# Mask products, one-hots and second bias of the first experts: 32 rows deep, or 128 with zeros

### What is the reference?

```python
logits = xf @ router_w.T + router_b
idx = jnp.argmax(logits, axis=-1)
w1t = jnp.take(W1, idx, axis=0)                                       # E=32, D=256, H=64
h = jnp.einsum('nd,ndh->nh', xf, w1t) + jnp.take(b1, idx, axis=0)
h = jax.nn.relu(h)
w2t = jnp.take(W2, idx, axis=0)
out = jnp.einsum('nh,nhd->nd', h, w2t) + jnp.take(b2, idx, axis=0)
out = jax.nn.relu(out)
```

### Which lines change?

The four tiles get all 128 partitions, and `hot` 128 columns. The rows beyond the 32 experts hold zeros: in `other` and `hot` they come out of the identity and of the comparison with the counting row, in `ones` from the turned one-hot. In `nots` they are -1, and meet zeros of `other`. `b2` has to be cleared by VectorE before the DMA writes its first 32 rows, and SP's queue waits for that.

```diff
-        b2 = sb("mo_b2", [E0, D], F32)
+        b2 = sb("mo_b2", [P, D], F32)
-        other = sb("mo_other", [E0, E0, H0], BF16)
+        other = sb("mo_other", [P, E0, H0], BF16)
-        hot = sb("mo_hot", [P, 2, E0], BF16)
-        nots = sb("mo_nots", [E0, PT], BF16)
-        ones = sb("mo_ones", [E0, PT], F32)
+        hot = sb("mo_hot", [P, 2, P], BF16)
+        nots = sb("mo_nots", [P, PT], BF16)
+        ones = sb("mo_ones", [P, PT], F32)
...
-            sp.dma_start(b2[:], a["L0_ffn_b2"]).then_inc(w_in, 16)
+            sp.wait_ge(b2_cleared, 1)
+            sp.dma_start(b2[0:E0, :], a["L0_ffn_b2"]).then_inc(w_in, 16)
...
-                    act.activation(nots[:, 0:n * P], p.bank[1][0:E0, P:P + n * P], ACT.Copy, bias=-1.0)
-                    act.activation(ones[:, 0:n * P], p.bank[1][0:E0, P:P + n * P], ACT.Copy).then_inc(hot_ready, 1)
+                    act.activation(nots[:, 0:n * P], p.bank[1][:, P:P + n * P], ACT.Copy, bias=-1.0)
+                    act.activation(ones[:, 0:n * P], p.bank[1][:, P:P + n * P], ACT.Copy).then_inc(hot_ready, 1)
...
-                        ins = pe.matmul(p.bank[1][0:E0, P + u * P:P + (u + 1) * P], hot[:, u, :], identb[:], start=True, stop=True)
+                        ins = pe.matmul(p.bank[1][:, P + u * P:P + (u + 1) * P], hot[:, u, :], identb[:], start=True, stop=True)
...
+            dve.memset(b2[:], 0.0).then_inc(b2_cleared, 1)
             dve.memset(rows[:, WIDTH // 2:WIDTH - COLS1[0], :], 0.0).then_inc(cleared, 1)
...
-            dve.tensor_scalar(other[:], spread(p.ident[0:E0, 0:E0], 2, [E0, E0, H0]), BIG, None, ALU.mult).then_inc(other_ready, 1)
+            dve.tensor_scalar(other[:], spread(p.ident[:, 0:E0], 2, [P, E0, H0]), BIG, None, ALU.mult).then_inc(other_ready, 1)
...
-                dve.tensor_tensor(hot[:, 0:n, :], spread(expert[:, 0:n], 2, [P, n, E0]),
-                                  spread(p.count[:, 0:E0], 1, [P, n, E0]), ALU.is_equal).then_inc(chosen, 1)
+                dve.tensor_tensor(hot[:, 0:n, :], spread(expert[:, 0:n], 2, [P, n, P]),
+                                  spread(p.count[:], 1, [P, n, P]), ALU.is_equal).then_inc(chosen, 1)
```

More of the change, by code:

```diff
@@ L678, in attention @@
             p.sem(f"gat_t_{x}") for x in ("at", "window", "idx", "rows", "scores", "p", "done", "steps", "begin"))
-        w_in, set_in, set_turned, set_ready, other_ready = (p.sem(f"mo_{x}") for x in ("w_in", "set_in", "set_turned", "set_ready", "other_ready"))
+        w_in, set_in, set_turned, set_ready, other_ready, b2_cleared = (
+            p.sem(f"mo_{x}") for x in ("w_in", "set_in", "set_turned", "set_ready", "other_ready", "b2_cleared"))
         W_LOADS = 5
```

### Where does the old version spend its time?

How to read it: one execution, slowest core, us unless ns; L and a number is a source line. 1 busy time by engine, 2 the same in 40 slices (tenths; PEclk the granted TensorE clock), 3 DMA queues, 4 the chain that set the end, 5 groups by cost and what they waited for, 6 DMA issues and landing times. The chain is left out here.

```text
span 3088.3 us, 39156 instructions
## 1 busy us (share of the span) xinstructions
PE 2609.3 (84%) x9508; PEld 1678.3 (54%) x9508; DVE 1777.8 (58%) x4151; ACT 907.5 (29%) x1799; POOL 1949.8 (63%) x1892
## 2 busy tenths in 40 slices
PE   4527999999999999999979971999999999940397
PEld 3415656665666666665545630666666666630165
DVE  5767555655556566656644005665555545454688
ACT  2212333333333333333223330333333333300321
POOL 6377645565567777877770007777777777777255
PEclk9857999999999999999999995999999999965699
DMA  7563544445444555555542237555556455443332
GB/s 250 114 185 88 147 135 141 130 142 153 146 138 141 155 164 154 151 154 153 159 139 82 76 131 247 149 155 158 148 152 187 140 150 150 142 123 102 113 126 70
DMA packets 257283, 443.01 MB, mean 143 GB/s; under 512 B 51178, under 2 KB 148066, under 8 KB 257186
## 3 DMA queue, kind: packets, MB, share of 16 engines
q0 software_dynamic: 84608, 232.41, 28.5%
q1 hardware_dynamic: 136626, 176.53, 16.7%
q10 hardware_dynamic: 35952, 33.04, 3.1%
HBM read 275.36 MB, written 166.45 MB: 143 GB/s over the span
## 5 line engine op out<-in xcount | busy, mean ns | idle before, releaser
L810 POOL DMA_INDIRECT gat_rows<-h_table,idx x799 | 902.3, 1129 | 421.4 <-issue 231.4
L1441 POOL DMA_INDIRECT rel_rows<-transformed,rel_idx x799 | 757.2, 948 | 476.1 <-issue 469.2
L1054 PE MATMUL bank<-tr_wr,tr_xt 128*128 128x512 f32 x1568 | 727.4, 603 | 38.1 <-ACT tr_row L903 33.2
L1054 PEld LDWEIGHTS bank<-tr_wr,tr_xt 128*128 128x128 f32 x1568 | 294.6, 192 | 329.8 <-issue 278.3
L1019 PE MATMUL bank<-mo_xt,mo_w 128*128 128x256 f32 (+1 forms) x1600 | 431.9, 393 | 15.1 <-ACT mo_ht L894 13.5
L903 ACT ACTIVATE tr_row<-bank 128x512 f32<-128x512 f32 x392 | 233.9, 598 | 674.8 <-PE bank L1054 660.0
L1496 PE MATMUL bank<-ex_xt,ex_w 128*128 128x512 f32 x896 | 420.6, 596 | 8.4 <-ACT ex_ht L1572 6.9
L1637 DVE SCALAR_TENSOR_TENSOR bank<-rel_rows,rel_now,bank 128x256 f32<-128x256 f32 x823 | 403.1, 490 | 40.3
L1505 PE MATMUL bank<-ex_w,ex_ht 128*128 128x256 f32 x1792 | 421.4, 380 | 0.0
L1505 PEld LDWEIGHTS bank<-ex_w,ex_ht 128*128 128x128 f32 x1792 | 341.4, 191 | 130.0 <-issue 93.8
L1037 PE MATMUL bank<-mo_w,mo_ht 128*128 128x256 f32 x1568 | 369.4, 381 | 4.3 <-ACT mo_ht L894 4.3
(11 more groups left out here) (295 smaller groups left out, 2240.6 us busy)
## 6 DMA issues: line engine op xcount, KB each, us to landing
transformed<-tr_row SPq DMA_DIRECT2D x392, 256.0 KB, 2.2
ys<-ex_y ACTq DMA_DIRECT2D x224, 128.0 KB, 2.0
gat_rows<-h_table,idx POOLq DMA_INDIRECT x799, 2.9
rel_rows<-transformed,rel_idx POOLq DMA_INDIRECT x799
ex_w<-L_ffn_W SPq DMA_DIRECT2D x16, 512.0 KB, 11.1
ff_ye<-ys SPq DMA_DIRECT2D x14, 512.0 KB, 7.4
h_table<-hrow SPq DMA_DIRECT2D x49, 132.0 KB, 2.5
records<-xa SPq DMA_DIRECT2D x49, 132.0 KB
```

Source lines behind the costliest of these rows:

```text
L810: pool.indirect_dma_start(out=rows[:, column(u, j), :], out_offset=None, in_=p.h_table[:], in_offset=bass.IndirectOffsetOnAxis(ap=idx[u][: ...
L1054: ins = pe.matmul(p.bank[6 + c % 2][:], xt2[:, k, u * P:(u + 1) * P], wr[:, k, m * CW:(m + 1) * CW], start=(k == 0), stop=(k == KD - 1))
L1441: pool.indirect_dma_start(out=rows[:, column(u, j), :], out_offset=None, in_=p.transformed[:], in_offset=bass.IndirectOffsetOnAxis(ap=idx[ ...
```

### How fast was the old version?

| | us |
|---|---|
| median of 3 runs | 3080.68 |
| span of the profiled execution | 3088.3 |
| PE busy | 2609.3 (84%) |
| POOL busy | 1949.8 (63%) |
| DVE busy | 1777.8 (58%) |
| ACT busy | 907.5 (29%) |
| POOL gathers of edge rows, L810, 799 of 1129 ns | 902.3 |
| PE relation products, L1054, 1568 of 603 ns | 727.4 |
| PE first layer of the experts, L1019, 1600 of 393 ns | 431.9 |
| PE second layer, L1037, 1568 of 381 ns | 369.4 |

### What did the forecast say?

TensorE was taken to bound the attention stage's early pairs, POOL's gathers the late ones. Savings of 42.1+1.5+8.2=51.8 us, less 0.3 and 1.5, gave 50.0 us: about 3030.5 us, range 3023 to 3045.

### Faster or slower?

The kernel now needs 1.6% less time.

The changed kernel takes 3031.26 us (median of 4 runs, 3029.83 to 3032.85) against 3081.24 us of the kernel before, timed with it: ratio 0.9836, 95% interval 0.9822 to 0.985, that is 46 to 55 us less. Its profiled span is 3028.8 us.

What follows compares the result with a forecast made beforehand.

Steps and rivals of the forecast that it cites:

- Price of a pair: TensorE's time for two node tiles in the attention stage falls 2.98 us, from 62.98 to 60.0.
- three terms: TensorE savings per pair: eight mask steps of the first expert layer 2.35 us, second bias 0.39, turning the one-hots 0.24.
- rival 2: Mask steps keep their loss, caused by data type; only bias and one-hot turning gain, about 3070 us; chance 0.04.
- rival 1: The f32 weight load behind each mask product is exposed: 2.3 us saved a pair, 3043 us; chance 0.08.
- rival 3: The height of the products isn't what costs, so nothing changes: 3080 us; chance 0.04.
- How far it counts: Attention stage: 14.1 pairs give 42.1 us, the pair up to 1224.5 gives 1.5, then nothing until 1625.6.
- Behind the last gather: Attention stage after TensorE's longest wait, ending at 1625.6 us: mask steps, turnings and biases there save 8.2 us.
- The memset: VectorE clearing b2 takes about 0.22 us; 0.3 us charged because VectorE's other work slides by it.
- The clock: Gaps begin one to three pairs earlier, lowering TensorE's granted clock; mostly hidden, 1.5 us taken off.
- Rival 4: Slower: TensorE gets a gap and loses clock in every pair, 3097 us; chance 0.04.
- Rival 5: Part of POOL's waits is VectorE's sum: pairs from 906 to 1224 give half, 3037 us; chance inside the forecast's 0.80.

Runs made afterwards that it cites:

- e1: Only the second bias made 128 rows deep (b2 and ones padded with zeros), against the kernel before: 3076.14 us against 3083.85, ratio 0.9975.
- e2: Only the mask products made 128 rows deep, second bias and one-hots as before, against the kernel before: 3043.09 us, ratio 0.9868.
- the repeated profile: The kernel before, unchanged, profiled once more: span 3084.3 us, attention stage 1694.3 us, dense pairs of 62.98 us.

### Why was the prediction right?

- **Price of a pair.** Forecast 2.98 us from four starts in the timeline for each kind of product; measured 3.00. Its three terms, 2.35, 0.39 and 0.24, were each run alone: 2.37, 0.39, 0.24. The argument from the earlier trace rows, that full-height f32 and bf16 follow each other freely, held: rival 2 fell with e1 and e2, rival 1 with e2 (60.61 and not 61.3), rival 3 with all.
- **How far it counts.** Forecast: TensorE's gain counts for 14.1 pairs, then half a pair's, then nothing till the last gather, which comes 43.3 us earlier with the memset's 0.3 taken off. It came 47.8 earlier, 47.4 counted from the stage's start. Where POOL starts its 39th tile and waits no more in either trace, it is 44.2 us earlier (1180.3 for 1224.5), 43.8 from the stage's start; against the repeated profile of before it is 42.2. The forecast lies between. The rest is POOL's own: from there to the last gather it took 391.6 us instead of 395.2 (394.8 in the repeated profile), for the same 245 gathers of edge rows, which were 280.4 us long instead of 283.1 (below). I had taken POOL's pace as fixed; by that this term was too small, by 4.1 us against the first profile and 2.1 against the second.
- **Behind the last gather.** Forecast 8.2 behind TensorE's wait for it; from the last gather to the last bias product 161.8 us instead of 169.8: 8.0.
- **The memset.** 0.27 us, and SP issued `b2` 1.78 us behind its first load of the stage, as before (144.91-143.13 and 144.50-142.72): it didn't wait. The 0.3 charged can't be seen in the stage.
- **The clock.** I charged 1.5 us for gaps in earlier pairs. Those came, one to two us long, in the two pairs from 1270.8 to 1398.0, but TensorE kept its clock in them: it is granted 1.00, and PE is busy 60.26 and 60.49 us. Only in the pair with the 6.4 us wait is it 0.95. What the clock costs in the last three pairs with waits is 9.3 us before and after (above). So the 1.5 us can't be seen. Rival 4 had no ground: none of the 15 dense pairs, up to 1270.8 us, has a gap.
- **The sum.** 50.0 forecast, 50 measured by the medians, 53.5 to 55.6 by the stages of the profiles. So the agreement to 1 us owes something to luck: the stage gained a little more than forecast, since POOL was faster and the charges of 0.3 and 1.5 us didn't show, and the timed runs' interval of 46 to 55 holds 50 and 53.5. The lower end of the range, 3023, was loosely worked out: 3.1 us a pair and no loss of clock give 43.8+1.5+8.5=53.8 us, so 3027.
- **The dense stretch.** In the busy digits PE's fourth slice is a 7, and so is the 21st, not 9 as I wrote ahead of the prediction. Nothing hangs on it: the sum starts at 287.2 us, in that slice, where the last of the early waits ends.
- **Rival 5**, that part of POOL's waits aren't TensorE's doing, didn't show: POOL gave 45.5 us of waits for 15 pairs of 3.0.

### What carries over to other kernels?

A product that contracts over 32 or 64 rows (or loads 32 weight columns) between full-height ones costs a switch of the array each way, here 0.12 to 0.2 us with nothing on TensorE's busy account to show it: look for weight loads that start only with their product, and pad with zeros to 96 or 128 rows (heights between 65 and 95 weren't run), which cost the products nothing here. What such a gain is worth is read from who waits for whom by stretch of the stage, since here a second engine took over at the end and kept about a quarter of it. Then the cheaper step may be to even out that engine's work over the stage, as the reordered tiles did for another 1.5%.

### What did the runs show of the hardware?

The issue of a gather on POOL takes 0.95 us alone and mostly 1.9 to 3 us when it starts beside one of VectorE's long adds over the gathered rows, which have two SBUF operands in f32. From the trace of the kernel before:

```profile
326.12 3.43 DVE L1209 TENSOR_TENSOR gat_rows<-gat_rows 128x2048 f32<-128x2048 f32 x2 [2.04 <-DVEq L1200]
326.18 3.05 POOL L810 DMA_INDIRECT gat_rows<-h_table,idx  x1 [0.30 <-issue]
329.46 2.54 DVE L1214 TENSOR_TENSOR gat_rows<-gat_rows 128x1056 f32<-128x1056 f32 x2
329.53 2.00 POOL L810 DMA_INDIRECT gat_rows<-h_table,idx  x1 [0.30 <-issue]
331.84 0.99 POOL L810 DMA_INDIRECT gat_rows<-h_table,idx  x1 [0.30 <-issue]
```
The first of the two adds in the row of L1214, shown by itself:
```profile
329.46 1.25 DVE L1214 TENSOR_TENSOR gat_rows<-gat_rows 128x1056 f32<-128x1056 f32 x1
```

It ends at 330.71, and the gather that started beside it ends at 331.53, 0.82 us later. In the POOL-bound stretch 53 and 54 of 267 issues are longer than 1.2 us, and each of the 107 starts while such an add or product runs and ends 0.76 to 0.82 us behind its end, as if its own work began only there. The nine issues in whose course a long add first starts take 0.94 to 0.95 us. The 53 long ones before take 59 us more than 0.95 each in all, the 54 after 55 us. How many start beside an add, and how early in it, depends on the two engines' phase, which any change upstream can shift: that would give the 3.6 us by which POOL was faster, though only the counts and lengths are measured, not the cause. The Trainium skill says (GPSIMD Engine Reference, section Specifications) that GpSimd's SBUF interfaces are shared with VectorE and contend with its instructions that have two SBUF inputs; the rows agree. No run here took the adds away to prove it.
